# Paged attention with cached keys gathered already turned: where the gathers stand and what the small tables wait for

## The chip, the cores and the metric

The kernel runs on the eight cores of one Trainium2 chip. Each core computes one batch element by itself; no core talks to another. The metric is the device time in microseconds (us) of the slowest core. Engines are named as in the profile: PE (matrix multiply; PEld is its weight load), DVE (vector), ACT (scalar), POOL (GpSimd), SP (which only issues transfers here).

## The reference, cut to what matters

Per batch element, with x of 128 tokens by 512 columns, all in float32:

```python
x = x + x @ W0[id0].T                      # layer 0, a matrix chosen by id
x = x + x @ W1[id1].T                      # layer 1, the same
# layer 2: attention, 8 groups (one key head, four query heads each), D = 128
q, k, v = x @ Wq.T, x @ Wk.T, x @ Wv.T
q, k = rope(rmsnorm(q) , pos), rope(rmsnorm(k), pos)
kc, vc = k_cache[block_table], v_cache[block_table]     # 16 pages of 32 rows: 512 cached rows
o = softmax(mask(q @ concat(kc, k).T / sqrt(D))) @ concat(vc, v)
x = x + o @ Wo.T
x = x + x @ W3.T + b3 + 2 * (x @ A[id3].T) @ B[id3]     # layer 3
```

Scores need the keys with D on the partitions, so a cached key row (one token, 128 values along it) has to be turned before it can be multiplied.

## The kernel before, in words

Every engine runs its own hand-written program, and semaphores order them. Products that must be exact are split: a value is written as a rounded high part (ACT, `high`) and the rest (`low`, a subtraction on DVE or POOL), and three matmuls replace one (`split_matmul`, L200 to L205). So each operand that PE reads costs one ACT and one DVE or POOL instruction as well.

**Start.** SP issues ids, inv_freq, x and the first weight piece (L288 to L291). POOL gathers W0 and W1 (two halves each, 512 KB a half, L332 to L335) and then four gathers of 256 KB with the cached keys and values of groups 0 and 1 (L347). When W0 has landed SP issues norm_w and two more pieces (L293 to L296); when the first key and value product is done (`kv_done`, L298) it issues the rest, as far as a ring of seven slots of 512 KB allows. PE multiplies with the identity to pass the time (L965), then does layer 0 and layer 1 (`layer`, L950). DVE adds x to each (L721 to L724, L742 to L744); between the two adds it makes the rope tables, for which it waits for norm_w (L725 to L740).

**Steps.** The attention is a pipeline over steps n = -1 to 8 (`steps`, L207). In step n PE makes the scores of group n, turns the cached keys of group n + 1 (`cached_keys`, L1016: four transposes into `ps_t[0]`), makes the queries and keys of group n + 1, turns and applies the probabilities of group n - 1, and projects group n - 2. Within a step the order on each engine is written out by hand (L1137 to L1209 for PE, L557 to L655 for ACT, L844 to L922 for DVE, L399 to L444 for POOL).

The cached keys of group g go through four hands: POOL issues the gather; PE turns them (L1026 to L1028, increments `kct_done`); ACT rounds them (`keys_high`, L498) from `ps_t[0]` into `kth`; DVE makes the rest (`keys_low`, L772) into `ktl` and increments `kct_lo`. PE waits for `kct_lo` before `scores(0)` of the next step (L1161), and also before it uses `ps_t[0]` for the second chunk of turned probabilities (`first_turns`, L1133).

POOL's gathers of the cache are 16, one per pair of groups and 128 rows, 256 KB each; they are issued in runs of four, four, two, two, two and two (`gather_caches`, L342, called in L347, L402, L413, L417 and L429). POOL also computes the small norms (`key_norm`, `query_norm`) and some of the low parts (`wq_low`, `wo_low`, `values_low`).

Of the kernel before, what the change touches and what calls it, by code (L numbers as in the profile page):

```python
# [26 lines left out]
ALU = mybir.AluOpType  # L27
ACT = mybir.ActivationFunctionType

P = 128  # L30
NCORES = 8
S, C = 128, 512
KC = C // P
# [8 lines left out]
SCORES_AT = (P, P + KEYS)  # L42
PER_GATHER = 2
NGATHER = N // PER_GATHER
THETA, EPS = 10000.0, 1e-6
# [5 lines left out]
PAGES_AT = 4  # L51
NIDS = PAGES_AT + LC + 1
PIECE = 1024
# [31 lines left out]

def build(nc, x_t, ids, w0, w1, pieces, kv, norm_w, inv_freq, b3, lora_a, lora_b, out):
    with ExitStack() as ctx:
# [23 lines left out]

        cache = sb("cache", [P, NGATHER, LC, PER_GATHER * 2 * D])
        kth, ktl = sb("kth", [P, 2, KEYS], F32R), sb("ktl", [P, 2, KEYS], F32R)
# [48 lines left out]
        ld_ring = [sem(f"ld_ring{n}") for n in range(SLOTS)]  # L162
        ld_kv = [sem(f"ld_kv{n}") for n in range(NGATHER)]
        st_out = sem("st_out")
# [55 lines left out]
        def cached(g, which):  # L220

            lo = (g % PER_GATHER * 2 + which) * D
            return cache[:, g // PER_GATHER, :, lo:lo + D]

        def cache_in(eng, g):
            eng.wait_ge(ld_kv[g // PER_GATHER], 16 * LC)

# [45 lines left out]
        @block.sync  # L273
        def _(sp):
            def load(i):
                kind, g, h = ORDER[i]
                if i >= SLOTS:

                    was, wg, wh = ORDER[i - SLOTS]
                    if was == "kv":  # L280
                        sp.wait_ge(kv_done, wg + 1)
                    elif was == "q":
                        sp.wait_ge(q_done, q_count(wg)) if wg < PLAIN else sp.wait_ge(wq_lo[wh], wg + 1 - PLAIN)
                    else:
                        sp.wait_ge(wo_lo[wh], wg + 1)
                sp.dma_start(ring[:, i % SLOTS, :], pieces[i, :, :]).then_inc(ld_ring[i % SLOTS], 16)

            sp.dma_start(ids_sb[:, :, :], ids).then_inc(ld_ids, 16)  # L288
            sp.dma_start(ifreq, inv_freq).then_inc(ld_freq, 16)
            sp.dma_start(x0t[:, :], x_t).then_inc(ld_x, 16)  # L290
            load(0)  # L291

            sp.wait_ge(ld_w0[1], 16)  # L293
            sp.dma_start(nw[:, :, :], norm_w).then_inc(ld_norm, 16)
            for i in range(1, 3):
                load(i)  # L296
# [12 lines left out]
        def _(pool):  # L309
# [26 lines left out]

            def gather_cache(n, c):
                gather(cache[:, n, c, :], kv[n], PAGES_AT + c, ld_kv[n])

            chunks = [(n, c) for n in range(NGATHER) for c in range(LC)]  # L340

            def gather_caches(count):  # L342

                for _ in range(count):
                    gather_cache(*chunks.pop(0))

            gather_caches(LC)  # L347

# [11 lines left out]
            def step(n, has):  # L360
# [102 lines left out]
        def _(act):  # L463
# [206 lines left out]
        def _(dve):  # L670
# [80 lines left out]
            def step(n, has):  # L751
# [113 lines left out]
                else:  # L865
# [6 lines left out]
                    if has(1):  # L872
                        keys_low()
                        query_rotation()
# [74 lines left out]
        def _(pe):  # L949
# [50 lines left out]
            def step(n, has):  # L1000
# [15 lines left out]
                def cached_keys(g):  # L1016

                    cache_in(pe, g)

                    if g > 2:  # L1020
                        pe.wait_ge(pt_lo, NCH * (g - 2))
                    elif g == 2:
                        pe.wait_ge(kct_lo, g)
# [97 lines left out]
                def first_turns():  # L1121
# [209 lines left out]
```

## Time and profile before

| | |
|---|---|
| median of 3 runs | 180.98 us (180.39 to 181.09) |
| the profiled execution's own time | 181.25 us |
| its span on the slowest core (core 0) | 179.4 us; 1.85 us lie around it |
| spans of the other cores | 172.9 to 177.6 us |
| busy on core 0 | PE 167.3 us (93%), DVE 137.3 (77%), ACT 125.5 (70%), POOL 101.9 (57%) |
| moved | 29.67 MB |

Busy shares are averages over stages with different limits. The profile is that of the slowest core; the traces of the others are there as well and are named where they are used.

### The profile page before, as it was taken

Reading aid. Unit: us, or ns where it says so; the run is one execution under the profiler, and the core shown is the slowest. Engines: PE = TensorE matmul, PEld = TensorE weight load, DVE = VectorE, ACT = ScalarE, POOL = GpSimd, SP = SyncE. Lnnn points to the kernel's source line nnn. Section 1 sums busy time; section 2 is a strip of 40 time slices with the busy share of each in tenths; the row PEclk is TensorE's granted clock in tenths of the full one; section 3 lists DMA queues with packets and bytes.
Section 4 is the critical chain, followed back from the end, with each engine's and each line's share of the span. In section 5 each row is a group of like instructions: output and inputs, shape, how many; then the busy total and the mean of one; then the engine's idle time right before and its main releaser. Section 6 shows DMA issues by size and latency. Waiting matters only on the chain.

```text
span 179.4 us, 3012 instructions; the slowest of 8 cores (172.9 to 179.4 us)
## 1 busy us (share of the span) xinstructions
PE 167.3 (93%) x990; PEld 148.2 (83%) x990; DVE 137.3 (77%) x316; ACT 125.5 (70%) x292; POOL 101.9 (57%) x103
## 2 busy tenths in 40 slices
PE   5919999995999999999999999999999999999983
PEld 5909997885897898889888988898889887888983
DVE  2700558595899799999799979996999499788932
ACT  2120044769699989888996998699869787889420
POOL 6770014777866570985188426633572528848860
PEclk9985999997899999999999999999999999999999
DMA  2978708999946616767437752554163323100001
GB/s 44 291 265 287 265 2 247 300 344 341 380 144 219 208 49 215 252 202 233 155 117 241 208 159 99 164 186 169 65 223 133 117 44 136 45 0 0 4 0 58
DMA packets 9023, 29.67 MB, mean 165 GB/s; under 512 B 1392, under 2 KB 1776, under 8 KB 9008
## 3 DMA queue, kind: packets, MB, share of 16 engines
q1 hardware_dynamic: 7056, 22.99, 39.1%
q0 software_dynamic: 1952, 6.49, 10.8%
q8 instruction: 8, 0.13, 0.3%
q14 instruction: 7, 0.06, 0.2%
HBM read 29.21 MB, written 0.26 MB: 164 GB/s over the span
## 4 chain that ended last, share of the span: by engine, by line
PE 72%; DMA 13%; DVE 7%; ACT 3%; issue 2%; SPq 1%; DVEq 0%; ACTq 0%
PE ps_a L203 8%; PE ps_a L205 8%; PE ps_a L204 8%; PE ps_t L1095 8%; DMA ring<-in_pieces 6%; PE ps_a L1087 6%; DMA probs<-in_w,rows_at 6%; PE ps_s L203 4%; PE ps_s L205 4%; PE ps_s L204 4%; PE ps_o L203 3%; PE ps_s L958 3%; PE ps_o L205 3%; PE ps_o L204 3%; DVE wol L672 2%
## 5 line engine op out<-in xcount | busy, mean ns | idle before, releaser
L513 ACT ACTIVATE probs<-probs,shift 128x640 f32<-128x640 f32 x32 | 26.7, 834 | 5.8 <-DVE shift L760 5.8
L760 DVE CUSTOM_DVE_ANT_0 probs<-ps_s,mask,rq 128x640 f32<-128x640 f32 x32 | 26.8, 876 | 1.5 <-PE ps_s L205 1.5
L311 POOL TENSOR_TENSOR wol<-ring,woh 128x1024 fp32r<-128x1024 f32 x7 | 20.8, 2974 | 11.4 <-ACT woh L465 11.4
L672 DVE TENSOR_TENSOR ptl<-ps_t,pth 128x512 fp32r<-128x512 f32 x37 | 24.6, 685 | 2.4 <-ACT pth L465 2.4
L311 POOL TENSOR_TENSOR wql<-ring,wqh 128x1024 fp32r<-128x1024 f32 x9 | 22.2, 2473 | 5.9 <-ACT wqh L465 5.9
L380 POOL TENSOR_TENSOR kss_e<-kss,eps 128x1 f32<-128x1 f32 x8 | 2.2, 270 | 40.4 <-ACT junk L538 40.4
L465 ACT ACTIVATE pth<-ps_t 128x512 fp32r<-128x512 f32 x37 | 21.2, 598 | 5.0 <-PE ps_t L1095 5.0
L203 PE MATMUL ps_s<-kth,qth 128*128 128x384 f32 (+1 forms) x64 | 21.0, 327 | 2.0 <-DVE qtl L672 2.0
L1095 PE MATMUL ps_t<-ident,probs 128*128 128x128 f32 x148 | 20.9, 272 | 0.1
L1095 PEld LDWEIGHTS ps_t<-ident,probs 128*128 128x128 f32 x148 | 17.8, 140 | 3.6 <-DVE ptl L672 0.6
L205 PE MATMUL ps_s<-kth,qtl 128*128 128x384 f32 (+1 forms) x64 | 20.5, 321 | 0.0
L204 PE MATMUL ps_s<-ktl,qth 128*128 128x384 f32 (+1 forms) x64 | 20.4, 320 | 0.0
L203 PE MATMUL ps_a<-pth,vh 128*128 128x512 f32 x40 | 18.3, 457 | 0.0
L314 POOL DMA_INDIRECT cache<-in_kv,rows_at x16 | 15.6, 977 | 4.2 <-issue 4.0
L465 ACT ACTIVATE wqh<-ring 128x1024 fp32r<-128x1024 f32 x16 | 16.8, 1053 | 1.4 <-DMA ring<-in_pieces 1.4
L204 PE MATMUL ps_a<-ptl,vh 128*128 128x512 f32 x40 | 15.8, 394 | 0.0
L205 PE MATMUL ps_a<-pth,vl 128*128 128x512 f32 x40 | 15.8, 394 | 0.0
L203 PEld LDWEIGHTS ps_s<-kth,qth 128*128 128x128 f32 x64 | 12.6, 198 | 3.4 <-issue 2.5
L1087 PE MATMUL ps_a<-ring,x2t 128*128 128x256 f32 x64 | 15.2, 380 | 0.0
L465 ACT ACTIVATE woh<-ring 128x1024 fp32r<-128x1024 f32 x14 | 14.6, 1056 | 0.0
L204 PEld LDWEIGHTS ps_s<-ktl,qth 128*128 128x128 f32 x64 | 12.7, 198 | 0.4
L1087 PEld LDWEIGHTS ps_a<-ring,x2t 128*128 128x128 f32 x64 | 11.6, 190 | 1.2
(186 smaller groups left out, 446.8 us busy)
## 6 DMA issues: line engine op xcount, KB each, us to landing
ring<-in_pieces SPq DMA_DIRECT2D x42, 512.0 KB, 4.5
x0t<-in_x_t SPq DMA_DIRECT2D x1, 256.0 KB, 3.6
cache<-in_kv,rows_at POOLq DMA_INDIRECT x16, 5.6
b_sb<-in_b SPq DMA_DIRECT2D x1, 256.0 KB, 4.4
out<-x1t SPq DMA_DIRECT2D x2, 128.0 KB, 1.8
qsin<-in_norm_w SPq DMA_DIRECT2D x1, 128.0 KB, 5.8
probs<-in_w,rows_at POOLq DMA_INDIRECT x4, 9.9
tables<-in_inv_freq SPq DMA_DIRECT2D x1, 32.0 KB, 3.1
```

Of the source, the lines that this page charges most:

```text
L203: nc.tensor.matmul(out_ap, lh, rh, start=start, stop=False)
L204: nc.tensor.matmul(out_ap, lh, rl, start=False, stop=False)
L205: return nc.tensor.matmul(out_ap, ll, rh, start=False, stop=stop)
L311: return pool.tensor_tensor(out_ap, in_ap, hi_ap.bitcast(F32), ALU.subtract).then_inc(s, 1)
L314: pool.indirect_dma_start(out_ap, None, table, bass.IndirectOffsetOnAxis(rows_at[0:n, col:col + 1], 0))\
L465: return nc.scalar.activation(out_ap, in_ap, ACT.Copy).then_inc(s, 1)
L513: nc.scalar.activation(row, row, ACT.Exp, bias=shift[:, par, h:h + 1], scale=-1.0, accum_out=rows[:, par, h:h + 1]).then_inc(exp_done, 1)
L672: return nc.vector.tensor_tensor(out_ap, in_ap, hi_ap.bitcast(F32), ALU.subtract).then_inc(s, 1)
L760: last = nc.vector.tensor_tensor_reduce(probs[:, par, h, :], ps_s[:, at_s:at_s + KEYS], mask[:, :], rq[:, par, h:h + 1], 3.0e38, ALU.add, ...
L958: last = nc.tensor.matmul(chunk[o], w[:, k * C + o * P:k * C + (o + 1) * P], xt[:, cols(k)], start=k == 0, stop=k == KC - 1)
L1087: last = nc.tensor.matmul(bank, x2t[:, cols(k)], piece("kv", n + 1)[:, w], start=k == 0, stop=k == KC - 1)
L1095: last = nc.tensor.transpose(pt_bank(n - 1, c)[:, h * S:(h + 1) * S], probs[:, prev, h, c * P:(c + 1) * P], ident[:, :])
```

## The change

The cached rows come in three tables where they came in four: `first_rows` (keys and values of groups 0 and 1; four gathers of 256 KB, as before), `rest_rows` (the keys of group 2 and the values of groups 2 to 7; four gathers of 448 KB), and `page_keys` (the keys of groups 3 to 7). The last is laid out on the host page by page and already turned, [page][D][group, token]; one gather brings one page to 128 partitions, 640 bytes each, 80 KB together, and there are 16.

For groups 3 to 7 PE turns nothing, ACT rounds straight from `turned_keys`, and the low part is made by POOL (`page_keys_low`) where DVE made it. PE waits for POOL's `page_lo` before the scores of these groups; ACT waits once for all 16 pages.

```diff
+FIRST, BY_ROW = 2, 3
+BY_PAGE = N - BY_ROW
...
+        def keys_split(eng, g):
+            eng.wait_ge(page_lo, g - BY_ROW + 1) if g >= BY_ROW else eng.wait_ge(kct_lo, g + 1)
...  SP
             sp.dma_start(ifreq, inv_freq).then_inc(ld_freq, 16)
+            sp.dma_start(nw[:, :, :], norm_w).then_inc(ld_norm, 16)
             sp.dma_start(x0t[:, :], x_t).then_inc(ld_x, 16)
...
             sp.wait_ge(ld_w0[1], 16)
-            sp.dma_start(nw[:, :, :], norm_w).then_inc(ld_norm, 16)
             for i in range(1, 3):
                 load(i)
-            sp.wait_ge(kv_done, 1)
+            sp.wait_ge(l1_done, KC)
             for i in range(3, len(ORDER)):
                 load(i)
...  POOL
-            gather_caches(LC)
+            def page_keys_low(g):
+                pool.wait_ge(page_hi, g - BY_ROW + 1)
+                low(by_page(ktl[:, g % 2, 0:L]), keys_of(g), by_page(kth[:, g % 2, 0:L]), page_lo)
+            gather_rows(first, first_rows, ld_first)
+            pool.wait_ge(l1_done, 1)
+            gather_page_keys(range(0, 3))
...
                 if n == -1:
                     key_norm()
+                    gather_page_keys(range(3, 5))
                     query_norm(0, 0)
-                    gather_caches(LC)
+                    gather_rows(rest, rest_rows, ld_rest)
...
                 elif n == 1:
                     values_low()
-                    gather_caches(2)
+                    gather_page_keys(range(5, 9))
+                    key_norm()
                     query_norm(2)
-                    key_norm()
                     wq_low(3, 1)
-                    gather_caches(2)
+                    gather_page_keys(range(9, 11))
                 elif n < N:
                     wo_low(n - 2, 1)
                     values_low()
+                    if n == 2:
+                        gather_page_keys(range(11, NPP))
+                    elif has(1):
+                        page_keys_low(n + 1)
...
                     if has(1):
                         key_norm()
                         query_norm(n + 1)
+                    if n == 2:
+                        page_keys_low(n + 1)
                     if has(2):
                         wq_low(n + 2, 1)
-                    if n in (2, 3):
-                        gather_caches(2)
...  ACT
                 def keys_high(g):
-                    act.wait_ge(kct_done, g + 1)
                     if g > 1:
                         act.wait_ge(s_done, 2 * (g - 1))
+                    if g >= BY_ROW:
+                        act.wait_ge(ld_page_keys, 16 * NPP)
+                        high(by_page(kth[:, g % 2, 0:L]), keys_of(g), page_hi)
+                        return
+                    act.wait_ge(kct_done, g + 1)
                     high(kth[:, g % 2, 0:L], ps_t[0][:, :], kct_hi)
...
-                        if has(1):
+                        if has(1) and n > 2:
                             keys_high(n + 1)
...
                     for c in () if n in (1, N - 1) else range(2, NCH):
                         probs_high(c)
+                        if c == 3 and n == 2:
+                            keys_high(n + 1)
...  DVE
-            dve.wait_ge(ld_x, 16)
-            for k in range(KC):
-                dve.wait_ge(l0_done, k + 1)
-                nc.vector.tensor_tensor(x1t[:, cols(k)], l0_chunk[k], x0t[:, cols(k)], ALU.add).then_inc(x1_made, 1)
             dve.wait_ge(ld_norm, 16)
...
             last.then_inc(rope_made, 1)
+            dve.wait_ge(ld_x, 16)
+            for k in range(KC):
+                dve.wait_ge(l0_done, k + 1)
+                nc.vector.tensor_tensor(x1t[:, cols(k)], l0_chunk[k], x0t[:, cols(k)], ALU.add).then_inc(x1_made, 1)
...
-                        keys_low()
+                        if n + 1 < BY_ROW:
+                            keys_low()
...  PE, in first_turns, in the step and in cached_keys
-                    if has(1):
+                    if has(1) and n + 1 < BY_ROW:
                         pe.wait_ge(kct_lo, n + 2)
...
-                        pe.wait_ge(kct_lo, n + 1)
+                        keys_split(pe, n)
...
-                    if has(1):
+                    if has(1) and n + 1 < BY_ROW:
                         cached_keys(n + 1)
```

## Rows read from the trace of the kernel before

**Rows 1.** All cores: span and mean granted clock.

```profile
core 0: 179.4 us, clock 0.970
...
core 5: 174.8 us, clock 1.000
```

**Rows 2.** Chain of waits, core 0: start us, us, what.

```profile
23.41 1.78 PE ps_a L1087 x8
25.21 0.33 SPq L286
...
46.31 0.44 PE ps_t L1027 x4
...
78.95 0.44 PE ps_t L1027 x4
...
96.41 0.44 PE ps_t L1027 x4
```

**Rows 3.** Timeline of PE, core 0: start, us, instruction, [idle before, releaser].

```profile
13.56 1.62 PE L958 MATMUL ps_s<-x0t,probs 128*128 128x128 f32 x6 [4.05 <-DMA probs<-in_w,rows_at]
...
42.59 0.66 PE L203 MATMUL ps_s<-kth,qth 128*128 128x384 f32 x1 [2.00 <-DVE qtl L672]
```

**Rows 4.** Timeline of PE, core 2, 9 to 30 us.

```profile
20.27 3.51 PE L1087 MATMUL ps_a<-ring,x2t 128*128 128x256 f32 x8 [2.65 <-DVE x2t L744]
```

**Rows 5.** Timeline of PE, core 5, 30 to 50 us.

```profile
37.72 0.44 PE L1070 MATMUL ps_o<-ident,qrot 128*128 128x128 f32 x2 [1.18 <-DVE qrot L787]
39.18 0.41 PE L203 MATMUL ps_s<-kth,qth 128*128 128x384 f32 x1 [0.92 <-DVE qtl L672]
```

**Rows 6.** Windows, core 0: stretch, length, busy PE PEld DVE ACT POOL, clock, DMA, GB/s.

```profile
12.00:15.00 3.00, 1.44 (x7) 1.47 (x8) 0.00 (x0) 0.00 (x0) 0.97 (x2) 0.50 0.95 358
...
42.00:45.00 3.00, 2.41 (x10) 2.44 (x11) 2.25 (x9) 2.97 (x14) 1.67 (x3) 0.59 1.01 336
...
70.00:72.00 2.00, 2.00 (x12) 1.62 (x11) 2.00 (x4) 2.00 (x7) 0.62 (x1) 1.00 0.99 383
```

**Rows 7.** Timeline of POOL, core 0.

```profile
25.67 0.19 POOL L380 TENSOR_TENSOR kss_e<-kss,eps 128x1 f32<-128x1 f32 x1 [12.39 <-ACT junk L538]
...
28.94 0.20 POOL L371 TENSOR_TENSOR qss_e<-qss,eps 128x2 f32<-128x2 f32 x1 [2.42 <-ACT junk L530]
...
33.94 0.94 POOL L314 DMA_INDIRECT cache<-in_kv,rows_at  x1 [0.30 <-issue]
...
64.89 1.29 POOL L311 TENSOR_TENSOR vl<-cache,vh 128x512 fp32r<-128x512 f32 x1
71.38 0.63 POOL L380 TENSOR_TENSOR kss_e<-kss,eps 128x1 f32<-128x1 f32 x1 [5.20 <-ACT junk L538]
```

**Rows 8.** Timeline of DVE, core 0.

```profile
22.78 0.52 DVE L744 TENSOR_TENSOR x2t<-ps_t,x1t 128x128 f32<-128x128 f32 x2 [0.78 <-PE ps_t L958]
...
36.07 0.36 DVE L794 SCALAR_TENSOR_TENSOR ps_a<-ps_a,rk,rope 128x128 f32<-128x128 f32 x1 [1.57 <-POOL rk L382]
...
39.56 0.43 DVE L787 TENSOR_TENSOR qrot<-ps_o,qsin 128x256 f32<-128x256 f32 x1
```

**Rows 9.** Timeline of ACT, core 0.

```profile
39.22 1.06 ACT L465 ACTIVATE wqh<-ring 128x1024 fp32r<-128x1024 f32 x1 [1.19 <-DMA ring<-in_pieces]
...
73.76 0.59 ACT L465 ACTIVATE pth<-ps_t 128x512 fp32r<-128x512 f32 x1
...
81.57 0.83 ACT L513 ACTIVATE probs<-probs,shift 128x640 f32<-128x640 f32 x1 [1.03 <-DVE shift L760]
...
89.77 0.60 ACT L465 ACTIVATE pth<-ps_t 128x512 fp32r<-128x512 f32 x1 [0.21 <-PE ps_t L1095]
```

**Rows 10.** DMA issues, core 0, windows 30–36, 93–98, 142–146; last, us to landing.

```profile
cache<-in_kv,rows_at POOLq DMA_INDIRECT x4, 8.6
...
cache<-in_kv,rows_at POOLq DMA_INDIRECT x2, 4.1
...
a_sb<-in_lora_a,rows_at POOLq DMA_INDIRECT x1, 3.1
```

More of the change, by code:

```diff
@@ L42 @@
 SCORES_AT = (P, P + KEYS)
-PER_GATHER = 2
-NGATHER = N // PER_GATHER
 THETA, EPS = 10000.0, 1e-6
@@ L51 @@
 PAGES_AT = 4
-NIDS = PAGES_AT + LC + 1
+KEYS_AT = PAGES_AT + LC
+NIDS = KEYS_AT + NPP + 1
+FIRST, BY_ROW = 2, 3
+BY_PAGE = N - BY_ROW
 PIECE = 1024
@@ L83, with build @@
 PIECE_AT = {p: i for i, p in enumerate(ORDER)}
-def build(nc, x_t, ids, w0, w1, pieces, kv, norm_w, inv_freq, b3, lora_a, lora_b, out):
+def build(nc, x_t, ids, w0, w1, pieces, first_rows, rest_rows, page_keys, norm_w, inv_freq, b3, lora_a, lora_b, out):
     with ExitStack() as ctx:
@@ L110, in build @@
         a_sb, down = sb("a_sb", [P, KC * RANK]), sb("down", [STACK, S], F32R)
-        cache = sb("cache", [P, NGATHER, LC, PER_GATHER * 2 * D])
+        first, rest = sb("first", [P, LC, FIRST * 2 * D]), sb("rest", [P, LC, (N - FIRST + 1) * D])
+        turned_keys = sb("turned_keys", [P, NPP, BY_PAGE * PSIZE])
         kth, ktl = sb("kth", [P, 2, KEYS], F32R), sb("ktl", [P, 2, KEYS], F32R)
@@ L162, in build @@
         ld_ring = [sem(f"ld_ring{n}") for n in range(SLOTS)]
-        ld_kv = [sem(f"ld_kv{n}") for n in range(NGATHER)]
+        ld_first, ld_rest, ld_page_keys = sem("ld_first"), sem("ld_rest"), sem("ld_page_keys")
+        page_hi, page_lo = sem("page_hi"), sem("page_lo")
         st_out = sem("st_out")
@@ L220, in cached, with by_page, keys_of @@
         def cached(g, which):
-            lo = (g % PER_GATHER * 2 + which) * D
-            return cache[:, g // PER_GATHER, :, lo:lo + D]
+            if g < FIRST:
+                return first[:, :, (g * 2 + which) * D:(g * 2 + which + 1) * D]
+            at = g - FIRST + which
+            return rest[:, :, at * D:(at + 1) * D]
+        def by_page(keys):
+            return keys.rearrange("p (j t) -> p j t", t=PSIZE)
+        def keys_of(g):
+            return turned_keys[:, :, (g - BY_ROW) * PSIZE:(g - BY_ROW + 1) * PSIZE]
         def cache_in(eng, g):
-            eng.wait_ge(ld_kv[g // PER_GATHER], 16 * LC)
+            eng.wait_ge(ld_first if g < FIRST else ld_rest, 16 * LC)
+        def keys_split(eng, g):
+            eng.wait_ge(page_lo, g - BY_ROW + 1) if g >= BY_ROW else eng.wait_ge(kct_lo, g + 1)
         def wo_split(g, h):
@@ L335, in _, with gather_rows, gather_page_keys @@
                 gather(w1_sb[:, h * PIECE:(h + 1) * PIECE], w1[h], 1, ld_w1[h])
[L337 to L345, printed above, removed]
-            gather_caches(LC)
+            def gather_rows(rows_of, table, s):
+                for c in range(LC):
+                    gather(rows_of[:, c, :], table, PAGES_AT + c, s)
+            def gather_page_keys(js):
+                for j in js:
+                    gather(turned_keys[:, j, :], page_keys, KEYS_AT + j, ld_page_keys)
+            def page_keys_low(g):
[4 more added lines that the diff above has]
+            gather_page_keys(range(0, 3))
             def wq_low(g, h):
@@ L1018, in cached_keys @@
                     cache_in(pe, g)
-                    if g > 2:
-                        pe.wait_ge(pt_lo, NCH * (g - 2))
-                    elif g == 2:
+                    if g == 2:
                         pe.wait_ge(kct_lo, g)
@@ L1290 @@
     by_kind = {"q": lambda g, h: wq[g, :, h], "kv": lambda g, h: wkv[g], "o": lambda g, h: wo[g, :, h], "w3": lambda g, h: w3[:, h]}
-    cache = np.stack([np.asarray(L2_cond_k_cache), np.asarray(L2_cond_v_cache)], axis=3)
-    cache = cache.reshape(PAGES * PSIZE, NGATHER, PER_GATHER * 2 * D)
+    keys, values = (np.asarray(c).reshape(PAGES * PSIZE, N, D) for c in (L2_cond_k_cache, L2_cond_v_cache))
+    first_rows = np.stack([keys[:, :FIRST], values[:, :FIRST]], axis=2).reshape(PAGES * PSIZE, FIRST * 2 * D)
+    rest_rows = np.concatenate([keys[:, FIRST:BY_ROW], values[:, FIRST:]], axis=1).reshape(PAGES * PSIZE, (N - FIRST + 1) * D)
+    page_keys = keys[:, BY_ROW:].reshape(PAGES, PSIZE, BY_PAGE, D).transpose(0, 3, 2, 1).reshape(PAGES * D, BY_PAGE * PSIZE)
     lora_a = flip(np.asarray(L3_cond_lora_As).transpose(0, 2, 1)).reshape(NL3 * P, KC * RANK)
@@ L1297 @@
     part = np.arange(P, dtype=np.int32)
-    rows_per_id = np.tile(np.array([P, P, P, RANK] + [PSIZE] * LC + [0], np.int32), (P, 1))
-    row_in_id = np.stack([part, part, part, part % RANK] + [part % PSIZE] * LC + [part * 0], axis=1).astype(np.int32)
+    rows_per_id = np.tile(np.array([P, P, P, RANK] + [PSIZE] * LC + [D] * NPP + [0], np.int32), (P, 1))
+    row_in_id = [part, part, part, part % RANK] + [part % PSIZE] * LC + [part] * NPP + [part * 0]
+    row_in_id = np.stack(row_in_id, axis=1).astype(np.int32)
     same = {
@@ L1302 @@
         "pieces": np.stack([by_kind[kind](g, h) for kind, g, h in ORDER]),
-        **{f"kv{n}": cache[:, n] for n in range(NGATHER)},
+        "first_rows": first_rows,
+        "rest_rows": rest_rows,
+        "page_keys": page_keys,
         "norm_w": np.tile(np.stack([np.asarray(L2_cond_q_norm_w), np.asarray(L2_cond_k_norm_w)]), (P, 1, 1)),
@@ L1316, in own @@
         ids = [np.repeat(i[b:b + 1], P)[:, None] for i in (id0, id1, id3, id3)]
-        ids = np.concatenate(ids + [page_cols, np.repeat(lens[b:b + 1], P)[:, None]], axis=1)
+        ids = np.concatenate(ids + [page_cols, np.tile(pages[b], (P, 1)), np.repeat(lens[b:b + 1], P)[:, None]], axis=1)
         return {"x_t": flip(np.asarray(x)[b]), "ids": np.stack([ids, rows_per_id, row_in_id], axis=1)}
@@ L1325 @@
     args += [[t[f"in_w{n}_{h}"] for h in range(2)] for n in range(2)] + [t["in_pieces"]]
-    args += [[t[f"in_kv{n}"] for n in range(NGATHER)]]
-    args += [t[f"in_{name}"] for name in ("norm_w", "inv_freq", "b3", "lora_a", "lora_b")]
+    args += [t[f"in_{name}"] for name in ("first_rows", "rest_rows", "page_keys", "norm_w", "inv_freq", "b3", "lora_a", "lora_b")]
     build(nc, *args, out)
```

## The prediction

> **What bounds the kernel now.** I looked at the cores first [rows 1]. Core 0 ends last, 4.6 us behind core 5, and it has the lowest granted clock, so the sum is made for core 0. Next the chain of waits on core 0: from about 46 us to 147 us it is PE nearly all the way. The same instruction returns every 17.46 us [rows 2], and in that stretch PE's timeline shows no idle entry. So in the middle a microsecond taken from PE is worth a microsecond, as long as the other engines keep up. The four transposes that go away take 0.44 us of each step [rows 2].
>
> Then PE's timeline in the first 45 us. On core 0 there are two holes [rows 3]: 4.05 us until W0 lands (layer 0 starts at 13.56 and runs at half clock, [rows 6]), and 2.00 us before the first scores of step 1 at 42.59. After the second the clock was 0.59 [rows 6]. On core 2 the hole is elsewhere [rows 4]: layer 1 is done, and PE waits 2.65 us for DVE, which has the rope tables in front of its second adds. On core 0 DVE waits for PE at that place, not the other way round [rows 8].
>
> **The change part by part, on core 0.**
>
> *Small tables early.* norm_w (128 KB) now goes ahead of x and W0. At the 358 GB/s of [rows 6] that is 0.37 us, and one issue more on SP. Below: 0, if the queues are still empty then; above: 0.4, the whole transfer in front of W0. I take +0.2. The DVE order saves core 2 its 2.65 us and saves core 0 nothing, since its tables were off the path.
>
> *Loads released by layer 1.* SP's next issues came at 25.21 [rows 2], after the first key and value product; they can now go at 23.4, where the chain leaves layer 1 for that product [rows 2], so 1.8 us earlier. What they bring is the second half of group 2's query weights, for which ACT waited 1.19 us until 39.22 [rows 9]. Worth between 0 and 1.2 us, if nothing else is late then.
>
> *What is late then: POOL.* A gather occupies POOL for 0.94 us and 0.30 to the next [rows 7], 1.24 together, whatever it carries. Three page gathers follow the first layer 1 result (22.78, [rows 8]) and end at 26.5; POOL was idle until 25.67 there [rows 7], so the key norm moves by about 0.9, and DVE uses that one only after its first query rotation: covered. Two more follow, and the query norm that stood at 28.94 [rows 7] comes at about 30.1. The four wide gathers behind it keep their 1.24, so the key norm of step 0 moves by 1.1 as well. DVE already waited 1.57 us for it, until 36.07 [rows 8], and now waits until 37.2; behind it stand the second pair of score rows and the query rotation that ended at 39.99 [rows 8]. That ends at 41.1; the turn (0.44, [rows 5]), ACT's high part (0.4) and DVE's low part (0.4) follow, and the scores start at 42.4 instead of 42.59. So the earlier loads give 0.2 here and not 1.2: DVE's wait for POOL takes the place of ACT's wait for the weights. With the +0.2 of the tables, step 1 starts where it did: **0**.
>
> *The wide gathers.* They carry 448 KB instead of 256. Group 2's keys are turned at 46.3 [rows 2]. The old ones landed 8.6 us after issue in that crowded stretch [rows 10], the last (issued at 33.94, [rows 7]) near 42.6. Issued 1.1 later and with 0.75 MB more at some 336 GB/s [rows 6], alone or beside as many bytes of pieces, that is 46 to 48: cost 0 to 1.7. I take 0, as the pieces they share the engines with start 1.8 us sooner, and so are 0.6 MB further when the gathers begin.
>
> *The clock after the hole.* Core 0 takes 136.8 us from the first scores of step 1 to its end (179.4 less 42.59), core 5 takes 135.6 (174.8 less 39.18). The difference of 1.2 us is the 0.59 stretch. Core 5 has its idle time there in two parts, 1.18 and 0.92, with the turn between [rows 5], and its clock is 1.000 [rows 1]. The new order makes core 0 like that: PE waits for the rotation, turns, waits again. Between 0 and -1.2; I take **-1.2**, the nearest row.
>
> *Five steps without transposes (2 to 6).* PE alone would give 5 x 0.44 = 2.2. But ACT has a run without a pause from the first exp of a step (81.57, [rows 9]) to the third turned chunk (89.77), where it waits only 0.21 for PE; and from that chunk DVE runs without a pause to the next step's first score rows, for which the exp waits. That ring of work holds about 0.2 us of slack a step, and neither what ACT nor what DVE loses makes it shorter: both stand beside the ring, ahead of the exp and behind the score rows. Ends: 5 x 0.21 = 1.05 and 2.2. I take **-1.5**: the ring for the middle steps, the whole for the first and what PE catches up at the end.
>
> *DVE's low part to POOL.* 128 x 512 costs 1.29 us on POOL [rows 7]. In steps 3 to 6 it stands in front of the key norm, where POOL idles about 5 us ([rows 7], and the same in each step): 0. If that cover went, it would cost the key rotation 1.3 us less what DVE gains.
>
> *Step 2.* Five page gathers follow the values' low part (64.89 + 1.29): they start at 66.3, the last at 71.4, the end is 72.5 where POOL used to begin the key norm at 71.38. DVE reaches the key rotation at about 73, so this is covered by a hair. ACT is not: it comes to the keys of group 3 behind the fourth turned chunk, done at 74.35 [rows 9], some 0.2 sooner now, and waits for all 16 pages. Landing after issue, bounded by rows: 3.1 for 32 KB with the engines almost free, 8.6 for 256 KB in the crowd [rows 10]. At 70 to 72 us the weight pieces fill the engines (0.99, [rows 6]), and in such traffic two gathers of 256 KB took 4.1 [rows 10]; I take 4.0, so 75.4. ACT then waits 1.3 us; queued behind it are the last turned chunk, the turned queries and the new key, for which DVE and then PE wait (last value product, scores of step 3). PE's slack there is 0.1. POOL's first `page_keys_low` waits for the same and ends about when the queries do. Cost **+1.2**, from +0.3 (3.1) to +5.8 (8.6).
>
> The row of the 32 KB gather is 3.1 us. The Trainium skill (DMA: Bandwidth & Descriptors, Anatomy of one DMA) gives a transfer about 2.0 us fixed and its bytes at 436 GB/s, an estimate of 2.1 us for that gather and 2.2 for a page; the trace shows 1.0 us more even when the engines were nearly free. By that rule ACT would find everything landed and the sum would be 178.5; I go by the rows.
>
> **Sum.** 0 - 1.2 - 1.5 + 1.2 = -1.5 us against the profiled execution: 181.25 - 1.5 = **179.7 us**. That execution stands 0.27 above the median shown, within what the runs differ by; I don't correct for it.
>
> **The rivals.**
>
> 1. *W0 lands in time on core 0.* Only core 0 has the 4.05 us hole, and nothing in the change shortens it; but it is one transfer's delay, and in a new program the tables lie elsewhere. For it: seven cores without. Against it: four executions with nearly the same time. Then the cores like core 5 set the end: 39.2 + 135.6 - 1.5 + 1.2 = 174.5, with the 1.85 around it 176.4; a core that keeps some other hole (the spans of the others reach 177.6) ends later. I say **177**.
>
> 2. *The pages land in time.* At 3.1 us the wait of ACT is 0.4 and PE's 0.3: **178.8**. For it: a page is 80 KB, nearer to the 32 KB row in size. Against it: 128 rows queue behind 512 KB pieces. The rule of the Trainium skill quoted above, from the same section, points to this case.
>
> 3. *Hidden anyway.* The clock falls again before step 1 (+1.2) while the wait in step 2 stands: **180.9**. For it: the total idle there hardly changes. No difference to be measured.
>
> 4. *Slower: the pages land late.* Place: ACT's one wait for 16 pages in the middle of step 2, with everything of PE's next half step behind it. Sixteen gathers of 640-byte rows may take the engines longer than their bytes say; no row has such rows in a crowd. At 8.6 us the price is 5.8 instead of 1.2: **184.3**. It decides when the last page lands later than about 6.2 us after its issue; then the time passes 181.9.
>
> That transposes and DVE's work do go away is plain in the code, so that the change does nothing at all is no case here.
>
> **How the numbers follow.** Forecast 0.35, W0 in time 0.22, pages in time 0.15, hidden 0.15, late 0.13. The forecast's own range is 178.6 to 181.0 (the ends of the step gain and of the start). Low end 175.5, to take in the first rival with the whole 2.2; high end 182.0, which takes in a landing of 6.3 us. Outside lie the rest of the late case and the best of the first, together under 2 in 10. A measurement of this kernel can tell about 0.5% from no change, here 0.9 us. Faster (under 180.1): 0.21 of the forecast, 0.22, 0.14 and 0.02, so 0.59. Same: 0.25. Slower: 0.16, mostly the late case.
>
> **What would show it.** In the profile of the changed kernel: no transposes into `ps_t[0]` after group 2, and steps of 17.0 to 17.25 us; before step 1 a PE hole that ends on DVE's query rotation, and clock 1.00 behind it; in step 2 an ACT wait on the page gathers of about 1.3 us and PE idle by nearly as much; no 2.65 us hole on core 2; core 0 still last, with layer 0 from 13.6 us. The forecast is wrong if another core is last, if steps stay at 17.46, or if ACT waits 0 or over 2 us for the pages.

## The result, and the profile after

The change made the kernel slower: a ratio of 1.043 (95% interval 1.038 to 1.047) to the kernel before on the same chip, 188.3 us in the profiled execution against 181.0 as the median of the kernel before. Of its six runs (median 192.8 us) three, in which two or four cores had a granted clock near 0.84, took 197 to 199 us, so the ratio is formed from the other three, 188.3 to 188.6. Forecast were 179.7 us and a range of 175.5 to 182.0. The spans of the profiled execution are 181.2 to 186.5 us, each core longer than before and core 0 last again [rows 1].

The starts of the first scores of a step, in PE's timeline of core 0, split the difference of 7.1 us in the span. First the kernel before (a step of 17.44), then the changed one.

```profile
59.58 0.34 PE L203 MATMUL ps_s<-kth,qth 128*128 128x384 f32 x1
77.02 0.33 PE L203 MATMUL ps_s<-kth,qth 128*128 128x384 f32 x1
...
146.83 0.33 PE L203 MATMUL ps_s<-kth,qth 128*128 128x384 f32 x1
```

```profile
11.59 1.10 PE L990 MATMUL ps_s<-x0t,probs 128*128 128x128 f32 x6 [1.90 <-issue]
...
40.62 0.41 PE L206 MATMUL ps_s<-kth,qth 128*128 128x384 f32 x1 [2.16 <-DVE qtl L702]
45.10 0.66 PE L1057 MATMUL ps_t<-ident,rest 128*128 128x128 f32 x4 [2.25 <-DMA rest<-in_rest_rows,rows_at]
60.14 0.34 PE L206 MATMUL ps_s<-kth,qth 128*128 128x384 f32 x1
...
81.11 0.80 PE L206 MATMUL ps_a<-pth,vh 128*128 128x512 f32 x1 [3.38 <-DVE ptl L702]
82.56 0.52 PE L206 MATMUL ps_s<-kth,qth 128*128 128x384 f32 x1
102.28 0.34 PE L206 MATMUL ps_s<-kth,qth 128*128 128x384 f32 x1
...
119.37 0.33 PE L206 MATMUL ps_s<-kth,qth 128*128 128x384 f32 x1
136.46 0.33 PE L206 MATMUL ps_s<-kth,qth 128*128 128x384 f32 x1
153.52 0.33 PE L206 MATMUL ps_s<-kth,qth 128*128 128x384 f32 x1
```

| core 0 | before | after | difference |
|---|---|---|---|
| step 1 starts | 42.59 | 40.62 | -1.97 |
| step 1 | 16.99 | 19.52 | +2.53 |
| step 2 | 17.44 | 22.42 | +4.98 |
| step 3 | 17.45 | 19.72 | +2.27 |
| steps 4 to 6, each | 17.45 | 17.08 | -0.37 |
| from step 7 to the end | 32.57 | 32.98 | +0.41 |

So the steps without transposes are shorter, from step 4 on. Three losses in steps 1 to 3 ate that many times over. (The +0.41 at the end stands behind DVE's last addition, which comes 2.7 us before the end for 2.2 before: it is in the transfer of the result, and PE's own part there hardly changed.) Step 1 has the 2.25 us that PE waited for the wide rows (45.10, the place of the turn at 46.31 in [rows 2]). For step 2 see ACT's timeline:

```profile
79.22 0.63 ACT L489 ACTIVATE kth<-turned_keys 128x512 fp32r<-128x512 f32 x1 [4.57 <-DMA turned_keys<-in_page_keys,rows_at]
82.80 0.60 ACT L489 ACTIVATE oth<-ps_a 128x512 fp32r<-128x512 f32 x1 [0.87 <-PE ps_a L208]
89.75 0.83 ACT L541 ACTIVATE probs<-probs,shift 128x640 f32<-128x640 f32 x1 [4.21 <-DVE shift L791]
```

ACT waits 4.57 us for the pages, and in step 3 4.21 us for DVE where it waited 1.03 before [rows 9]. What keeps DVE is seen by laying POOL's timeline beside DVE's, POOL first:

```profile
73.21 0.95 POOL L329 DMA_INDIRECT turned_keys<-in_page_keys,rows_at  x1 [0.30 <-issue]
...
79.93 1.27 POOL L326 TENSOR_TENSOR ktl<-turned_keys,kth 128x512 fp32r<-128x512 f32 x1 [3.63 <-ACT kth L489]
81.15 2.38 POOL L326 TENSOR_TENSOR wql<-ring,wqh 128x1024 fp32r<-128x1024 f32 x1
84.59 2.38 POOL L326 TENSOR_TENSOR wol<-ring,woh 128x1024 fp32r<-128x1024 f32 x1 [1.06 <-ACT woh L489]
```

```profile
81.96 2.39 DVE L858 TENSOR_SCALAR probs<-probs,rrows 128x640 f32<-128x640 f32 x2
85.06 2.98 DVE L702 TENSOR_TENSOR wol<-ring,woh 128x1024 fp32r<-128x1024 f32 x1
```

Both DVE instructions start beside a POOL instruction that is already running and end 0.8 and 1.1 us after it. In step 4 the same two take 1.02 and 1.21 us (102.08 and 103.91); POOL's `wql`, there from 99.25 to 101.66, is over by then. The chain of waits of core 0 says the same: 5.93 us of DMA from the last page gather (73.21), then ACT, then DVE (2.39 of `probs`), and PE again only from 89.71.

The windows (stretch, length, busy PE PEld DVE ACT POOL, clock, DMA share, GB/s) show the clock behind the hole in step 1, the traffic in which the pages landed, and the clock behind the hole of step 2:

```profile
45.00:48.00 3.00, 2.90 (x12) 2.39 (x13) 1.55 (x5) 2.15 (x4) 1.67 (x2) 0.72 0.99 344
48.00:51.00 3.00, 3.00 (x16) 2.53 (x15) 0.87 (x2) 1.97 (x5) 2.31 (x3) 0.71 0.78 264
...
72.00:76.00 4.00, 3.93 (x26) 3.09 (x24) 2.38 (x7) 2.65 (x5) 3.52 (x6) 1.00 0.96 300
76.00:80.00 4.00, 1.29 (x4) 0.62 (x4) 0.71 (x2) 0.78 (x2) 0.37 (x2) 1.00 0.54 215
80.00:84.00 4.00, 2.89 (x9) 2.60 (x10) 3.60 (x6) 3.13 (x7) 3.53 (x2) 0.55 0.00 0
84.00:88.00 4.00, 4.00 (x15) 3.58 (x15) 4.00 (x5) 1.54 (x3) 3.41 (x2) 0.59 0.40 131
```

### The profile page after: what moved, and what is told of

Its sections match the earlier page's. It is cut to its first block, busy times and chain, and to the rows that moved or that the text cites. A ratio compares the mean times of both kernels' runs of the same rounds, so it can differ in the third digit from the quotient of the medians.

```text
span 186.5 us, 2975 instructions; the slowest of 8 cores (181.2 to 186.5 us)
## 1 busy us (share of the span) xinstructions
PE 169.0 (91%) x970; PEld 147.2 (79%) x970; DVE 137.7 (74%) x311; ACT 124.4 (67%) x292; POOL 116.5 (62%) x116
## 4 chain that ended last, share of the span: by engine, by line
PE 52%; DMA 15%; POOL 12%; issue 7%; DVE 7%; ACT 4%; POOLq 0%; ACTq 0%; DVEq 0%
DMA rest<-in_rest_rows,rows_at 7%; POOL turned_keys L329 6%; PE ps_a L206 6%; PE ps_t L1125 6%; PE ps_a L207 6%; PE ps_a L208 6%; DMA probs<-in_w,rows_at 4%; PE ps_a L1117 4%; DMA turned_keys<-in_page_keys,rows_at 3%; PE ps_s L206 3%; PE ps_o L206 3%; PE ps_s L990 3%; PE ps_s L208 3%; PE ps_s L207 3%; PE ps_o L208 2%
## 5 line engine op out<-in xcount | busy, mean ns | idle before, releaser
L326 POOL TENSOR_TENSOR wol<-ring,woh 128x1024 fp32r<-128x1024 f32 x7 | 20.0, 2859 | 13.2 <-ACT woh L489 13.2
L329 POOL DMA_INDIRECT turned_keys<-in_page_keys,rows_at x16 | 16.8, 1047 | 11.0 <-PE ps_t L990 7.0
L489 ACT ACTIVATE wqh<-ring 128x1024 fp32r<-128x1024 f32 x16 | 16.9, 1059 | 2.2 <-DMA ring<-in_pieces 2.2
L399 POOL TENSOR_TENSOR kss_e<-kss,eps 128x1 f32<-128x1 f32 x8 | 1.7, 217 | 20.8 <-ACT junk L566 20.8
L208 PEld LDWEIGHTS ps_s<-kth,qtl 128*128 128x128 f32 x64 | 12.6, 197 | 0.0
```

Of the source, the lines that this page charges most:

```text
L208: return nc.tensor.matmul(out_ap, ll, rh, start=False, stop=stop)
L326: return pool.tensor_tensor(out_ap, in_ap, hi_ap.bitcast(F32), ALU.subtract).then_inc(s, 1)
L329: pool.indirect_dma_start(out_ap, None, table, bass.IndirectOffsetOnAxis(rows_at[0:n, col:col + 1], 0))\
L489: return nc.scalar.activation(out_ap, in_ap, ACT.Copy).then_inc(s, 1)
```

## The experiments

The chips granted different clocks (the kernel before took 183.9, 184.7, 190.3 and 188.7 us on the four that were used), so a time is given beside that of the kernel before on its own chip, and step lengths are core 0's unless another is named. The changed kernel itself wasn't timed on any of these four, so what an edit gains over it is read from step lengths and waits. And where some cores had a lower clock, that lengthens the kernel before most, in which PE is busy nearly all the way: on the chip of 184.7 us its median spans are 176.1 us on cores 0 to 3 (clock about 0.99) and 180.1 on cores 4 to 7 (about 0.95), those of "Wide rows first" 184.9 and 184.0. Equal times there don't mean that an edit made good the whole loss.

**Pages early.** All gathers out of step 2.

```diff
             gather_rows(first, first_rows, ld_first)
+            gather_page_keys(range(0, 5))
             pool.wait_ge(l1_done, 1)
-            gather_page_keys(range(0, 3))
+            gather_page_keys(range(5, 8))
...
-                        gather_page_keys(range(11, NPP))
```

> The changed kernel with its sixteen page gathers issued earlier: 0 to 4 right behind the first cache rows, 5 to 7 after the second layer, 8 and 9 before step 1, 10 to 15 in step 1, none in step 2. Nothing else differs. Theory A (the last pages land late, ScalarE's single wait for all sixteen holds step 2 by 4.6 us, and the slow copies of step 3 only follow from that delay): step 2 back from 22.4 to about 17.5 us, step 3 from 19.7 to about 17.5, so about 188.3 - 7.2 = 181 us. Rival B (the wait holds step 2, but step 3's slow copies come from GpSimd's new order and stay): 188.3 - 5.0 = about 183.3 us. Rival C (the pages are not what is waited for, the wide gathers and the cold TensorE clock are): 187 to 188.3 us. All expect step 1 to keep its 2.2 us wait for the wide rows, or to lengthen it where more pages are issued ahead of them.

192.3 us median (before 183.9; ratio 1.044, 1.036 to 1.052): a miss. ACT's wait for pages was gone on all cores, and step 2 took 17.97. Step 3 still took 19.98, with 2.28 and 3.05 us for DVE's two instructions: the slow pair doesn't depend on the late pages, as rival B says. And the start got worse on cores 0 to 3, where step 1 began at 48.59 on core 0 (39.26 on core 4). PE's timeline of core 1 in layer 0, a few of its entries:

```profile
14.41 0.27 PE L989 MATMUL ps_s<-x0t,probs 128*128 128x128 f32 x1 [1.84 <-issue]
...
19.56 0.61 PE L989 MATMUL ps_a<-x0t,probs 128*128 128x128 f32 x2 [2.42 <-issue]
```

"issue" says that PE waited for nothing that the profile shows. The five gathers between 14 and 20 us are the only edit there, and step 1 began 8 us later on core 0; by what way isn't settled.

**Pieces held for the pages.**

```diff
+                if i == 18:
+                    sp.wait_ge(ld_page_keys, 16 * NPP)
                 sp.dma_start(ring[:, i % SLOTS, :], pieces[i, :, :])
```

> The changed kernel with one wait more on SyncE: weight piece 18, and so every later one, is issued only once all sixteen pages have landed. Theory A (the pages of step 2 land 5 to 6 us after their issue because weight pieces fill the DMA engines at 72 to 78 us): the last page lands some 3 to 4 us after its issue, as the pages issued in step 1 do, ScalarE's wait falls from 4.6 to about 2.5 us, and the time is about 186 us, if the pieces that now start later are still in time. Rival B (the late landing is the gather's own, from its issue and its small rows): landing stays at 5 to 6 us, the wait stays at 4.6 us, and the time is 188.3 us or more.

187.9 us median (183.8 to 189.0; before 183.9). ACT's timeline and the window:

```profile
75.02 0.63 ACT L491 ACTIVATE kth<-turned_keys 128x512 fp32r<-128x512 f32 x1 [0.95 <-DMA turned_keys<-in_page_keys,rows_at]
```

```profile
74.00:76.00 2.00, 1.68 (x10) 1.01 (x8) 1.62 (x5) 1.05 (x3) 1.78 (x4) 1.00 0.13 41
```

From the start of the last issue (72.50) to ACT it is 2.52 us, on five cores 2.5 to 2.7 and on one 3.97 (two had no wait); in the changed kernel 4.5 to 7.5 on all eight. Step 2 fell from 22.42 to 18.27, step 3 stayed at 20.05. So the weight pieces make the pages late, as theory A has it, and the loss in step 3 has another cause. The times spread too far to give it a price.

**POOL waits for DVE.**

```diff
                         page_keys_low(n + 1)
+                        pool.wait_ge(wo_lo[0], n)
                     if has(2):
                         wq_low(n + 2, 1)
```

> The changed kernel with one wait more on GpSimd: from step 2 on, its low half of the query weights starts only when VectorE has done its low half of the output weights of that step, so that GpSimd's and VectorE's long subtractions stand less beside each other. Theory A (step 3 is 2.3 us longer because VectorE's normalise, 2.39 us for 1.02, and its output weights, 2.98 for 1.22, run beside GpSimd's subtractions): these come back to about 1.0 and 1.2 us and the time is about 188.3 - 2.3 = 186 us. Rival B (step 3 is long because it starts from a late step 2, and the slow subtractions are not on its path): the time stays at 188.3 us, or rises where GpSimd now comes late.

188.8 us (ratio 1.029, 1.022 to 1.035). DVE's pair came back to 1.02 and 1.21 us, but step 3 took 20.10. `wql` now ran from 83.20 to 85.57, and PE, which needs it for the queries of the next group, waited 0.36 us for it. More went to PE's clock, behind the hole that the pages had left in step 2 (the first twelve score products of step 3 took 3.2 us from 80.23, for 1.8 at the upper clock on core 1 of the kernel with all three edits):

```profile
80.00:82.00 2.00, 2.00 (x9) 1.90 (x8) 1.55 (x5) 1.53 (x3) 0.00 (x0) 0.50 0.00 0
82.00:84.00 2.00, 2.00 (x9) 1.90 (x8) 1.32 (x2) 1.22 (x3) 0.80 (x1) 0.50 0.00 0
```

PE is busy throughout at the lower level, and from 96 to 100 us the clock is 0.81. So this edit shows that the pair is normal apart from POOL, and not what POOL's order is worth.

**Group 3's low half on DVE.**

```diff
-                    if n == 2:
-                        page_keys_low(n + 1)
                     if has(2):
                         wq_low(n + 2, 1)
...
                             probs_low(c)
+                            if n == 2 and c == 3:
+                                dve.wait_ge(page_hi, 1)
+                                low(by_page(ktl[:, nxt, 0:L]), keys_of(BY_ROW), by_page(kth[:, nxt, 0:L]), kct_lo)
```

> The changed kernel with one instruction moved: the low half of group 3's keys is made by VectorE in step 2 (behind its fourth low half of the probabilities), not by GpSimd between the query norm and the low half of the query weights. Pages and gathers as after the change. Theory A (that instruction of 1.29 us makes GpSimd start its query weights about 1.3 us later, so that they hold VectorE's normalise up, and the output weights after it): VectorE's normalise at the start of step 3 takes 1.02 us instead of 2.4, its output weights 1.2 instead of 3.0, step 3 about 17.5 us instead of 19.7, and the time falls by 2 us to about 186.2 us; the 4.6 us of the page wait stay. Rival B (GpSimd is late from the five page gathers of step 2, not from this instruction): the slow pair stays, step 3 stays at 19.7, and the time is 188.3 us or more.

188.0 us (before 184.7). In DVE's timeline both are normal:

```profile
82.30 1.02 DVE L856 TENSOR_SCALAR probs<-probs,rrows 128x640 f32<-128x640 f32 x2
...
84.57 1.22 DVE L700 TENSOR_TENSOR wol<-ring,woh 128x1024 fp32r<-128x1024 f32 x1
```

Step 3 took 17.71 us, although the five gathers of step 2 stood where they were: one instruction of 1.29 us ahead of `wql` on POOL made step 3 2 us longer. The step went as theory A said; the median says less, since ACT waited 5.35 us for pages here and step 2 took 23.43.

**Both.** The two edits above in one kernel.

> The changed kernel with both edits that were tried singly: group 3's low half on VectorE, and weight pieces from the 18th held until the sixteen pages have landed. If the page wait (about 4 us of step 2) and the order on GpSimd (about 2.3 us of step 3) are two causes that add up: step 2 about 18, step 3 about 17.5 us, and about 6 us less than the changed kernel, 182 us, within 0.5% of the kernel before. If step 3's extra comes with something else: 184 to 185 us.

186.4 us (185.4 to 195.5; before 184.7): a miss. DVE's new instruction, and POOL's at the time:

```profile
74.22 2.56 DVE L702 TENSOR_TENSOR ktl<-turned_keys,kth 128x512 fp32r<-128x512 f32 x1
```

```profile
73.86 2.37 POOL L328 TENSOR_TENSOR wql<-ring,wqh 128x1024 fp32r<-128x1024 f32 x1
```

With the pages in time it meets `wql`, which began 0.36 us earlier, and takes 2.56 us instead of 0.69 (in the kernel without the hold `wql` was over first). PE stood for 2.11 us, and step 2 took 21.16 us where 18 was expected. Behind this hole PE was busy at a low clock:

```profile
78.00:80.00 2.00, 2.00 (x7) 1.78 (x6) 1.52 (x5) 0.88 (x3) 0.00 (x0) 0.50 0.98 299
80.00:82.00 2.00, 2.00 (x10) 2.00 (x9) 1.77 (x3) 1.87 (x3) 1.09 (x1) 0.50 0.88 248
```

PE works throughout at the lower level (1.2 GHz), and step 3 took 19.01 us with DVE's pair at 1.02 and 1.22.

**Wide rows first.**

```diff
+                if i == 8:
+                    sp.wait_ge(ld_rest, 16 * LC)
                 sp.dma_start(ring[:, i % SLOTS, :], pieces[i, :, :])
```

> The changed kernel with one wait more on SyncE: weight piece 8, and every later one, is issued only when the four wide gathers have landed. Theory A (the wide rows land 9.6 to 13 us after their issue because weight pieces share the DMA engines with them): they land in about 6 us, TensorE's wait of 2.25 us for them in step 1 falls under 0.5 us, and the time falls by about 2 us, to 186 us, if pieces 8 to 13 are still in time. Rival B (four gathers of 450 KB take that long by themselves): the wait stays, the pieces come later, and the time is 188.3 us or more.

188.4 us (before 184.7). PE's wait for the wide rows was gone on all eight cores, and step 1 fell from 19.52 to 17.82. Step 2 took 23.07, with ACT waiting 5.20 us for pages. Of the 1.70 us that step 1 gave, 0.65 went in its later start (41.27 for 40.62) and 0.65 in step 2, so that step 3 began only 0.4 us sooner (82.16 for 82.56). Theory A on the cause, rival B on the time.

**All three edits** (DVE's low half, both holds).

> The same two edits and the hold of the pieces from the 8th until the wide rows have landed. If all three losses (wide rows in step 1, pages in step 2, GpSimd's order in step 3) are separate and add up, 188.3 - 2.2 - 4 - 2.3 = about 180 us, under the kernel before by the 1 to 1.5 us of the earlier start. If holding pieces back only shifts the wait to the weights of steps 1 and 2: 182 us or more.

184.3 us (183.4 to 185.6; before 184.7): no difference to be measured in the time, which cores 4 to 7 set at clocks near 0.95. Cores 0 to 3, at 0.98 to 0.99, took 179.6 to 180.4 us, the kernel before 175.9 to 176.3 there. Steps 1 to 3 took 18.00, 20.54 and 17.20 us. On core 0 step 2 kept 3.21 us of ACT's wait, although pieces were held: the last page came 4.66 us after its issue with the engines at 0.18 and less. That was not expected. On cores 1, 2 and 4 ACT didn't wait for pages, and step 2 still took 20.17, 19.99 and 19.45 us: there DVE's new instruction meets `wql`, as in the kernel with both edits. Core 1, DVE first and then POOL:

```profile
74.70 1.76 DVE L704 TENSOR_TENSOR ktl<-turned_keys,kth 128x512 fp32r<-128x512 f32 x1
```

```profile
73.52 2.40 POOL L330 TENSOR_TENSOR wql<-ring,wqh 128x1024 fp32r<-128x1024 f32 x1 [0.81 <-ACT wqh L491]
```

So the low half on DVE ends the loss of step 3 only by opening another in step 2, wherever the pages are in time.

**Pages one step later.** Groups 2 and 3 by rows, 4 to 7 by page.

```diff
-FIRST, BY_ROW = 2, 3
+FIRST, BY_ROW = 2, 4
...
-                        if has(1) and n > 2:
+                        if has(1):
                             keys_high(n + 1)
...
-                        if c == 3 and n == 2:
-                            keys_high(n + 1)
```

with the wide rows one group of keys larger and POOL's `page_keys_low` of step 2 gone.

> The changed kernel with the boundary between the two kinds of keys moved by one group: groups 2 and 3 come by rows and are turned on TensorE, only groups 4 to 7 come by page, so the pages are first needed one step later, and group 3's split is back where the kernel before has it. The gathers stay where the change puts them. Theory (three separate losses; two of them hang on group 3 being the first by page): ScalarE's wait for pages is gone although they land as late as before, VectorE's normalise at the start of step 3 takes 1.02 us again, step 2 about 18 us (1.1 us late from GpSimd's key norm behind five gathers) and step 3 about 17.4 us; TensorE's 2 us wait for the wide rows stays; 188.3 - 4.4 - 2.3 + 0.3 for one group turned again = about 182 us. Rival (the pages just move the wait into step 3): 186 us or more.

192.8 us (before 190.3; ratio 1.016, 1.010 to 1.022), on a chip that granted core 0 a mean clock of 0.925. ACT waited for no page on any core, and DVE's normalise took 1.02 us on seven cores (1.26 on core 0, beside `wql`). PE's wait for the wide rows rose to 3.1 to 4.5 us on seven cores. The two losses of steps 2 and 3 were gone, the first one grew.

**The same, with the wide rows first** (the hold of piece 8, and one page gather moved from step 2 to step 1).

> The same boundary, with weight pieces from the 8th held until the wide rows have landed, and one page gather moved from step 2 into step 1's idle time on GpSimd. If the three losses are separate: step 1 about 17 to 18 us, step 2 about 17.6, step 3 about 17.4, and about 180 us, 0.5 to 1% under the kernel before. If the held pieces only move the wait to the weights: 182 us or more, as the kernel with the boundary alone.

188.3 us (before 190.3): ratio 0.993 (0.988 to 0.998), so 0.7% under the kernel before, on a chip where all cores were granted 0.88 to 0.94. Against the changed kernel only the ratios can be set side by side (1.043 on its own chip). No wait for pages or wide rows on any core. ACT still waited up to 3.4 us for held weight pieces in step 1, and PE stood 0.2 to 1.2 us there on cores 0 to 4 and 7; the windows of core 5, its slowest:

```profile
40.00:58.00 18.00, 17.89 (x93) 15.92 (x94) 14.98 (x36) 15.64 (x46) 15.15 (x18) 0.81 0.93 282
58.00:76.00 18.00, 18.00 (x94) 15.87 (x92) 14.86 (x31) 14.78 (x34) 15.01 (x13) 0.81 0.51 160
76.00:94.00 18.00, 18.00 (x89) 15.84 (x88) 13.97 (x31) 13.99 (x33) 8.32 (x9) 0.81 0.50 155
```

On this core PE is busy from end to end, at the clock of that chip.

**TensorE kept busy in the hole.**

```diff
+                        if n == 2 and c == NCH - 1:
+                            for _ in range(12):
+                                nc.tensor.matmul(ps_t[0][:, 0:P], ident[:, :], ident[:, :], start=True, stop=True)
                         values(c)
```

> The changed kernel with twelve matmuls of 128 columns more on TensorE ahead of the last value product of step 2, into a bank that nothing reads then, so that TensorE does not stand idle through all of ScalarE's wait. Theory A (a part of step 2's and step 3's loss is TensorE at the low clock level behind the hole): granted clock in 80 to 88 us above the 0.50 to 0.68 of the changed kernel, and 0.5 to 1.5 us less than 188.3. Rival B (behind the hole ScalarE and VectorE carry the chain, not TensorE): the clock rises and the time stays within 0.5 us of 188.3, or rises by the matmuls added.

192.9 us (before 190.3; ratio 1.016, 1.009 to 1.022), on the chip with the low clocks, so the time alone decides nothing. The window of 84 to 88 us, where the changed kernel has 0.59:

```profile
84.00:88.00 4.00, 2.93 (x12) 2.17 (x12) 4.00 (x5) 0.93 (x2) 4.00 (x2) 1.00 0.40 131
```

The clock is at its upper level, PE merely idles more, and steps 2 and 3 take 22.09 and 20.00 us (22.42 and 19.72 in the changed kernel). Rival B: behind that hole DVE and POOL carry the chain.

**The start alone.** The kernel before with norm weights, tables and released pieces as changed, and its own gathers and transposes.

```diff
+            sp.dma_start(nw[:, :, :], norm_w).then_inc(ld_norm, 16)
             sp.dma_start(x0t[:, :], x_t).then_inc(ld_x, 16)
...
-            sp.wait_ge(kv_done, 1)
+            sp.wait_ge(l1_done, KC)
...
-            dve.wait_ge(ld_x, 16)
...
             last.then_inc(rope_made, 1)
+            dve.wait_ge(ld_x, 16)
```

> The kernel before with the parts of the change that touch only its start: norm weights loaded ahead of x, VectorE's tables ahead of its additions, and the weight pieces from the fourth on released by the second layer instead of the first key product. The cache rows, their gathers and the turning of the keys stay as in the kernel before. Theory A (as predicted: the start gains nothing but the clock that TensorE keeps): 181.0 - 1.0 = about 180 us. Rival B (the weight pieces now come early enough to start step 1 earlier by 2 us on the slowest core, as core 0 shows after the change): about 179 us. Rival C (the norm weights delay the first layer's rows by about 1 us on the cores that started earliest): 181 to 182 us.

182.5 us median (180.7 to 183.7) against 183.9 (182.8 to 187.0): 0.8% less, between the theories, but with ranges that overlap, so no gain is shown. Core 0 began step 1 at 39.25, with clock 1.00 from 36 to 51 us. Layer 1 began later on cores 1 to 4 than in the trace of the kernel before (17.4, 15.6, 17.7 and 17.5 us for 13.4, 13.8, 14.1 and 15.5) and earlier on the other four (14.0 to 15.5 for 15.9 to 19.6).

**Norm weights later.** The kernel with group 3 by rows and the wide rows first, with the norm weights issued behind x and the first piece.

> The kernel with group 3 by rows and the pieces held for the wide rows, with the norm weights loaded behind x and the first weight piece, no longer ahead of both; everything else of the early start stays. Theory A (the norm load ahead of the first layer's rows is what makes layer 1 start at 14.5 to 16.9 us on cores 1 to 3 after the change, 13.4 to 14.1 before): layer 1 starts near 14 us on these cores and the time is 1 to 2 us under that of the kernel with the norm first, about 1.5% under the kernel before. Rival B (the stalls inside layer 0 come from the other traffic of the start, the gathers and the first piece): layer 1 starts as late as with the norm first, and the time is 0.7% under the kernel before, as there.

187.5 us median (186.3 to 188.3) against 188.7 (186.8 to 190.6): 0.6% less, as with the norm first. Layer 1 began at 14.0 to 14.3 on cores 4 to 7, but still at 15.4 to 16.9 on cores 0 to 3. Rival B. On core 0, at clock 1.000, steps 1 to 3 took 17.10, 17.45 and 17.10 us: all three losses are gone at once, on this core. On cores 1 to 3 steps 2 and 3 are as short, but step 1 took 19.48, 20.24 and 20.11 us, with PE idle for 2.0 to 3.4 us in it. On core 1 that leads back to ACT's wait for a weight piece that was held for the wide rows:

```profile
48.70 1.06 ACT L489 ACTIVATE wqh<-ring 128x1024 fp32r<-128x1024 f32 x1 [4.38 <-DMA ring<-in_pieces]
```

On cores 2 and 3 the cause is open. And the 0.6% comes from cores 4 to 7, at clocks of 0.90 to 0.92; on cores 0 to 3, at 0.98 to 1.00, the median spans are 175.4, 178.8, 177.1 and 180.0 us against 175.7, 176.4, 176.4 and 176.1. At the upper clock no run shows this kernel to be faster.

## Why the prediction was wrong, step by step

- **Step 2, +1.2** is the largest miss: +4.98. The mechanism was named, as the forecast's wait and as the late rival, and the size failed. The last gather went out at 73.21 instead of 71.4 (the first of the five alone took 1.92 us of POOL, and step 2 began 0.6 late), and the page was used 6.0 us after, not 4.0. In the prediction's own sum that is 1.2 + 1.8 + 2.0 = 5.0, so nearly half of the miss is the late issue, which the sum had at 71.4. The row of two 256 KB gathers was the wrong neighbour; four pieces of weights stand in the same stretch, and with the pieces held the page needed 2.5 to 2.7 us on most cores. The Trainium skill (DMA: Bandwidth & Descriptors, Anatomy of one DMA) gives an estimate of 2.2 us for it: with the pieces held the traces show 2.5 to 2.7 us on ten of 17 cores and 3.8 to 4.7 on the other seven, and in the traffic of the changed kernel 4.5 to 7.5, two to three times as much, so by that rule the case came out wrong.
- **DVE's low part to POOL, 0** failed in step 2: +2.27 in step 3. I asked only whether the 1.29 us stood in front of the key norm, and said that the first `page_keys_low` "ends about when the queries do". What is queued behind it is `wql`, and that then runs into DVE's normalise (2.39 us for 1.02). Moving the one instruction off POOL took that away (step 3 17.71).
- **The wide gathers, 0** failed: PE waited 2.25 us, beyond my bound of 1.7, and with 0.26 to 3.26 on all cores but core 1. The pieces that started sooner did not get out of the way; holding them back ended the wait (step 1 17.82).
- **The clock, -1.2**: the clock before step 1 was 1.00, as said. What that is worth no run shows clear of the spread: the start alone took 1.4 us less at the median, with ranges that overlap. But the wide rows made a new hole in step 1, with 0.72 and 0.71 in the windows of 45 to 51 us. So a low clock followed the hole after all, 4.5 us into the step.
- **Step 1 starts where it did, 0**: on core 0 1.97 earlier. Layer 0 began at 11.59 for 13.56 [rows 3], which is the first rival's way, and DVE had layer 1's first result at 20.02 for 22.78 [rows 8]. Of these 2.76 us 0.8 were lost again, as described: DVE waited 2.20 us for POOL's key norm (1.57 before [rows 8]), and PE 0.58 and 2.16 in two parts. On core 1 layer 1 began 3.2 us later (16.59 for 13.43) and step 1 at 40.70 for 37.31; I saw no price there, and its cause is open: it is there with the old gathers (the start alone) and with the norm weights put back.
- **Five steps without transposes, -1.5** was right where it could be seen: -0.37 a step, between the 0.21 of the ring and PE's 0.44. What PE was to catch up at the end did not come.

The late rival was right in its place and its sign, but priced at 184.3, and its own mark, a landing over 6.2 us, was not reached on core 0 (6.0): the late issue, which it did not have, did the rest. It was one mechanism, and the time holds three: its own, the wide rows and POOL's queue. The last two I had taken as covered, by a cover that the change itself moved.

## What to carry to other kernels

When an instruction moves to another engine, ask of every later instruction on that queue which one it will now run beside, not only who waits for it. Price a gather's landing by a row with the same neighbours in its window, and count when it can be issued; where it lands late, making it needed one step later worked here, and issuing it sooner did not. Fixing one of several waits in a row may only hand its time to the next, as holding weight pieces for the rows did (4.38 us of ACT's wait), so read step lengths, not totals, when edits are tried singly.

## What the runs showed of the hardware

- In these traces DVE and POOL instructions from SBUF to SBUF didn't run side by side: the one that started second ended after the first. DVE 1.02 became 2.39 us, 1.22 became 2.98, 0.69 became 2.56; the other way round POOL's `wol` took 3.12 for 2.40 behind DVE's. DVE's instructions that read PSUM kept 0.68 beside the same POOL work. The Trainium skill (SBUF — State Buffer, SBUF: two separate sides) calls the pair of ports an exclusive lock that the first holds for its whole instruction; the trace agrees to within about 0.2 us.
- In these runs the clock behind a hole of PE cost time where PE carried the chain there: nothing to be seen in step 3 of the changed kernel (the filled hole), up to 1.8 us of step 3 in the kernel with both edits (19.01 against 17.20 in that with all three, clock 1.00; DVE's pair took the same in both).
- With weight pieces held (DMA share at most about 0.36) a page of 80 KB was used 2.5 to 2.7 us after its issue in ten readings and 3.8 to 4.7 in seven. Why there are two groups is open.
